# A graph network of four layers on one core: degrees taken from the tile of sums, ring blocks loaded a stage earlier, and blocks that end without GpSimd's drain

## The chip, the core and the metric

The kernel is one program on one core of a Trainium2 chip, with five engines: TensorE (PE, matmuls into PSUM), VectorE (DVE), ScalarE (ACT), GpSimd (POOL) and SyncE (SP), which here only issues transfers. The metric is the device time of one execution in microseconds (us).

## The reference, cut to what matters

There are 3125 nodes with 256 features and 50,000 edges sorted by destination. Four layers follow one another, each with a residual and a layer norm:

```python
x = layernorm(x + L0(x))   # three graph convolutions: segment_sum(h[src] * norm, dst), norm from the node degrees
x = layernorm(x + L1(x))   # attention over the edges: segment_max, exp, segment_sum
x = layernorm(x + L2(x))   # edge features through a small MLP, summed by dst, then three dense layers (256-1024-1024-256)
x = layernorm(x + L3(x))   # two attention layers
```

The degree of a node is the number of edges that end in it plus one, and `norm` is `1/sqrt(deg[src]*deg[dst])`.

## The kernel before

The nodes are cut into NB = 25 blocks of P = 125. The edges become dense tables in DRAM, one row block for each block of destinations: `a_dram` (edge counts, f16, 25 x [128, 3125], 781 KB each), `m_dram` (the same as a mask, bf16), and `e_dram` (the summed edge features of each node, and in its last column the node's degree). The program is a row of stages. Each is one `nc.Block()`: every engine runs its own list of instructions, and at the block's end all five meet in a barrier.
The stages are: windows (L99, which edges meet which block), edges (L304), the three convolutions in `stage_aggregate` (L861), `recycle` (L60 clears the semaphores, L62 is one more barrier), projection (L1157) and attention (L1338) of layer 1, `stage_aggregate` again for layer 2, the dense MLP (L1644), `recycle`, and projection and attention twice for layer 3.

In the edge stage each block of nodes is three sub-blocks of W = 42 destinations. TensorE sums one-hot products over pairs of edge tiles, ScalarE (L479) and VectorE (L410, L411) empty the sums into `a_out` and `e_out`, two sides that alternate, and VectorE (L394) makes the mask `m_out` from `a_out`, one sub-block into the next block of nodes. GpSimd stores all of it. Its `body(b, side)` (L340) waits for the emptied sums, issues three stores (L344, L346, L347), waits until they have landed, frees that side (`s_free`), loads the degree column of `e_dram` back from DRAM into `k.deg` (L351), waits for the mask, stores it (L354) and waits until that has landed (`s_mfree`). Before the first block GpSimd loads `xs` (L338). SyncE streams the edge features `ea` (L326, L334).

`stage_aggregate` reads `a_dram` through a ring of GB = 5 slots. SyncE fills the slots (L624), then loads the stage's weights (L650). VectorE first scales `xs` by `1/sqrt(deg)` and splits it into two f16 parts (L809, L815), in five groups; behind the first group it adds the identity to the first three ring slots (L1023), waiting for each slot's transfer. TensorE (L912) multiplies three ring slots by the parts, group by group. GpSimd issues the 12 loads of the later projections (L682 to L688) and has nothing more to do until the MLP.

Of the kernel before, what the change touches and what calls it, by code (L numbers as in the profile page):

```python
# [22 lines left out]
P = 125  # L23
# [186 lines left out]

def stage_edges(nc, k, eaT, ee_w1, ee_b1, x):

# [14 lines left out]
    with ExitStack() as ctx:  # L227
# [75 lines left out]

        with nc.Block() as block:  # L304
            @block.sync
            def _(sp):
# [26 lines left out]
                sp.wait_ge(s_ea, t * 16 + 16)  # L333
                sp.dma_start(ea[:, bass.ds(t % 4, 1)].rearrange("p a e -> p (a e)"), eaT[:, 0:2 * P]).then_inc(s_ea, 16)  # L334

            @block.gpsimd
            def _(pool):
                pool.dma_start(k.xs[:], x.rearrange("(b p) d -> p b d", p=P)).then_inc(s_x, 16)  # L338

                def body(b, side):  # L340
                    pool.wait_ge(s_out_a, b * SUBS + (SUBS + 2))
                    pool.wait_ge(s_out_v, b * SUBS + (SUBS + 2))
                    pool.sem_inc(s_seen, 1)
                    pool.dma_start(dram(k.a_dram, b), a_out[:, side].rearrange("p c n -> p (c n)")).then_inc(s_store, 16)  # L344
                    rows = dram(k.e_dram, b)
                    pool.dma_start(rows[0:2 * W].rearrange("(s p) d -> p s d", s=2), e_out[:, side, 0:2]).then_inc(s_store, 16)  # L346
                    pool.dma_start(rows[2 * W:P], e_out[0:P - 2 * W, side, 2]).then_inc(s_store, 16)  # L347
                    pool.wait_ge(s_store, b * 48 + 48)
                    pool.sem_inc(s_free, 1)
                    with nc.allow_non_contiguous_dma(reason="one column"):  # L350
                        pool.dma_start(col(k.deg, b), rows[:, D:D + 1]).then_inc(s_deg, 16)  # L351
                    pool.wait_ge(s_masks, b + 2)
                    pool.sem_inc(s_seen, 1)
                    pool.dma_start(dram(k.m_dram, b), m_out[:]).then_inc(s_mstore, 16)  # L354
                    pool.wait_ge(s_mstore, b * 16 + 16)
                    pool.sem_inc(s_mfree, 1)

                body(0, 0)
                with pool.Fori(0, NB // 2) as it:
                    body(it * 2 + 1, 1)  # L360
                    body(it * 2 + 2, 0)
                pool.wait_ge(s_deg, 16 * NB)
                pool.wait_ge(s_x, 16)
# [454 lines left out]

def stage_aggregate(nc, k, name, ring, passes, at_once, ahead, owns, mw=None, then=()):

# [7 lines left out]
    with ExitStack() as ctx:  # L828
# [31 lines left out]
        rows_of = er if gin else z  # L860
        with nc.Block() as block:  # L861
            @block.sync
            def _(sp):
                for i in range(GB):
                    ring.load(sp, k, i, i)
                for own in owns:
# [272 lines left out]
def stage_project(nc, k, name, mx, source, norm, pw):  # L1139

    with ExitStack() as ctx:
# [13 lines left out]
        ps_y = [k.ps[0:P, 3 + m, 0:D + 2] for m in range(3)]  # L1156
        with nc.Block() as block:  # L1157
            @block.sync
# [111 lines left out]
def stage_attention(nc, k, name, mx, finish, bias=None, out=None):  # L1270
# [12 lines left out]
    with ExitStack() as ctx:  # L1283
# [53 lines left out]

        with nc.Block() as block:  # L1338
            @block.sync
# [641 lines left out]
def program(nc, ins, outs):  # L1981
    TAKEN.clear()
    with ExitStack() as ctx:
# [12 lines left out]
        k.m_dram = nc.dram_tensor("m_dram", (NB, 128, N), BF16).ap()  # L1996
        k.e_dram = nc.dram_tensor("e_dram", (NB, P, D + 1), F32).ap()
        with ExitStack() as early:
            sbe = sb_of(nc, early)
            k.lo_iota = sbe("lo_iota", [P, PAD], F16)  # L2000
            k.low = sbe("low", [P, 2 * NPAIR], F32)
            k.windows = sbe("windows", [1, 2 * (NS + 1)], I32)
            k.t_iota = sbe("t_iota", [P, NB, W], U16)
            k.key = sbe("key", [P, 2, 2 * NPAIR], F32)
            k.dst_f = sbe("dst_f", [P, 2 * NPAIR], F32)
            k.dst_iota = sbe("dst_iota", [P, W], F32)
            k.begin = sbe("begin", [P, NS], F32)
            stage_windows(nc, k, ins["dst"], ins["srcT"], ins["dstT"])
            stage_edges(nc, k, ins["eaT"], ins["L2_gnn_ee_w1"], ins["L2_gnn_ee_b1"], ins["x"])
        p3 = Projection(nc, ctx, "p3", ins["L3_gnn_W1"], None, ins["L3_gnn_a1_src"], ins["L3_gnn_a1_dst"])  # L2010
        p4 = Projection(nc, ctx, "p4", ins["L3_gnn_W2"], None, ins["L3_gnn_a2_src"], ins["L3_gnn_a2_dst"])
        first = ExitStack()
        p1 = Projection(nc, first, "p1", ins["L1_gnn_Wv"], ins["L1_gnn_bv"], ins["L1_gnn_wq"], ins["L1_gnn_wk"],
                        ins["L1_gnn_bq"], ins["L1_gnn_bk"])
        with ExitStack() as gcn:
            sbg = sb_of(nc, gcn)
            pa, pb = sbg("parts_a", [P, NB, 2 * D], F16), sbg("parts_b", [P, NB, 2 * D], F16)
            ring = Ring(nc, gcn, "a_ring")
            owns = [Own(nc, gcn, f"g{n}", ins[f"W{n}T"], ins[f"L0_gnn_b{n}"]) for n in (1, 2, 3)]
            stage_aggregate(nc, k, "gcn", ring, [(pa, "gcn", pb), (pb, "gcn", pa), (pa, "last", None)], 3, 2, owns,  # L2020
                            then=[p1, p3, p4])
        recycle(nc)
# [57 lines left out]
```

## Time and profile before

| | |
|---|---|
| median of 3 runs | 3155.88 us (3152.77 to 3159.24) |
| profiled execution, its own time | 3155.71 us |
| its span in the trace | 3154.2 us |
| TensorE busy | 2799.9 us (89%) |
| VectorE busy | 2400.3 us (76%) |
| ScalarE busy | 1510.0 us (48%) |
| GpSimd busy | 121.6 us (4%) |
| mean granted clock of TensorE | 0.957 |

A busy share is a mean over all stages. DRAIN and semaphore instructions are not counted as busy; they stand in the rows of the engine's sequencer (POOLq, ACTq, ...). A transfer that GpSimd issues shows as a POOL row for as long as its issue takes, and the time to its landing stands apart.

### The profile page before, as it was taken

Reading aid. Unit: us, or ns where it says so; the run is one execution under the profiler, and the core shown is the slowest. Engines: PE = TensorE matmul, PEld = TensorE weight load, DVE = VectorE, ACT = ScalarE, POOL = GpSimd, SP = SyncE. Lnnn points to the kernel's source line nnn. Section 1 sums busy time; section 2 is a strip of 40 time slices with the busy share of each in tenths; the row PEclk is TensorE's granted clock in tenths of the full one; section 3 lists DMA queues with packets and bytes.
Section 4 is the critical chain, followed back from the end, with each engine's and each line's share of the span. In section 5 each row is a group of like instructions: output and inputs, shape, how many; then the busy total and the mean of one; then the engine's idle time right before and its main releaser. Section 6 shows DMA issues by size and latency. Waiting matters only on the chain. (4 is left out here: it accounts for less than half of the span.)

```text
span 3154.2 us, 53653 instructions
## 1 busy us (share of the span) xinstructions
PE 2799.9 (89%) x14076; PEld 1912.7 (61%) x14077; DVE 2400.3 (76%) x5669; ACT 1510.0 (48%) x2967; POOL 121.6 (4%) x180
## 2 busy tenths in 40 slices
PE   4999999995999999599897979999977999878887
PEld 2444444442666666487784646766755777657775
DVE  5888999995556555799977757777758888588886
ACT  1555566663111111455553236666645556455556
POOL 0000111111000000000000010000000000000001
PEclk9999999997999999799998989999988999989999
DMA  2233334444433332534205521000023332333321
GB/s 70 54 93 93 115 115 133 133 145 155 138 112 122 132 123 81 163 114 127 85 21 187 182 51 20 0 0 0 0 96 110 122 123 62 105 106 117 122 62 41
DMA packets 190297, 302.15 MB, mean 96 GB/s; under 512 B 30857, under 2 KB 166432, under 8 KB 190182
## 3 DMA queue, kind: packets, MB, share of 16 engines
q1 hardware_dynamic: 175814, 249.40, 25.7%
q0 software_dynamic: 14368, 51.37, 4.5%
q8 instruction: 54, 0.88, 0.1%
q14 instruction: 61, 0.50, 0.0%
HBM read 252.71 MB, written 47.98 MB: 95 GB/s over the span
## 5 line engine op out<-in xcount | busy, mean ns | idle before, releaser
L1576 PE MATMUL ps<-h_att,t_p 125*125 125x257 f32 x3750 | 865.0, 389 | 95.4 <-DVE t_p L1523 64.8
L1576 PEld LDWEIGHTS ps<-h_att,t_p 125*125 125x125 f32 x3750 | 704.4, 191 | 248.2 <-DVE t_p L1523 107.7
L1402 ACT ACTIVATE t_e<-t_rrow,q 125x625 f32<-125x625 f32 x375 | 303.5, 809 | 277.7 <-DVE t_p L1523 274.7
L1512 DVE TENSOR_TENSOR t_e<-t_e 125x1250 f32<-125x1250 f32 (+1 forms) x195 | 274.0, 1405 | 70.1 <-ACT t_e L1404 68.3
L1523 DVE SCALAR_TENSOR_TENSOR t_p<-t_e,m_counts 125x625 f32<-125x625 f32 x375 | 298.8, 805 | 28.1 <-PE ps L1576 16.7
L912 PE MATMUL ps<-parts_a,a_ring 125*125 125x512 f16 x1250 | 283.5, 384 | 33.6 <-DVE a_ring L1023 31.9
L1404 ACT ACTIVATE t_e<-t_rrow,q_slope 125x625 f32<-125x625 f32 x375 | 300.3, 801 | 0.0
L549 PE MATMUL ps<-marks,low_hot 125*128 125x504 f16 x1524 | 283.6, 316 | 7.1 <-DVE marks L425 6.8
L425 DVE TENSOR_SCALAR marks<-t_iota,begin,key 125x1050 f16<-125x1050 uint16 x508 | 279.4, 550 | 0.0
L556 PE MATMUL ps<-r_e,dst_hot 125*42 125x257 f32 x1016 | 273.0, 391 | 0.0
L1437 DVE SCALAR_TENSOR_TENSOR m_qmax<-m_masks,q,m_qmax 125x625 f32<-125x625 bf16 x288 | 249.5, 866 | 3.6
L912 PEld LDWEIGHTS ps<-parts_a,a_ring 125*125 125x125 f16 x1250 | 171.2, 138 | 130.1 <-DVE parts_a L815 31.6
L549 PEld LDWEIGHTS ps<-marks,low_hot 125*128 125x128 f16 x1524 | 116.5, 98 | 184.7 <-DVE marks L425 97.6
L469 ACT ACTIVATE f_hilo<-ea 128x250 f16 x255 | 105.3, 413 | 252.7 <-PE ps L531 161.7
L489 ACT ACTIVATE r_e<-ps 125x512 f32 x254 | 151.9, 598 | 53.0 <-PE ps L556 53.0
L530 PE MATMUL ps<-w_hi_e,f_hilo 128*125 128x256 f16 x510 | 136.7, 293 | 42.8 <-DVE f_hilo L402 36.4
L1724 PE MATMUL ps<-mw_hi,m_ut_hi 128*125 128x512 f16 x400 | 154.6, 387 | 11.0 <-ACT m_ut_hi L1804 10.8
L556 PEld LDWEIGHTS ps<-r_e,dst_hot 125*42 125x42 f32 x1016 | 100.4, 118 | 95.7 <-issue 46.4
L1804 ACT ACTIVATE m_ut<-ps,mw_cols 128x125 f32<-128x125 f32 x400 | 145.5, 498 | 21.1 <-PE ps L1715 21.1
L912 PE MATMUL ps<-parts_c,a_ring 125*125 125x512 f16 x625 | 141.4, 384 | 13.5 <-DVE a_ring L1023 13.5
L1724 PE MATMUL ps<-mw_lo,m_ut_hi 128*125 128x512 f16 x400 | 153.1, 383 | 0.0
L402 DVE SCALAR_TENSOR_TENSOR f_hilo<-ea,f_hilo 64x250 f16<-64x250 f16 x255 | 106.5, 418 | 55.3 <-ACT f_hilo L469 47.5
(290 smaller groups left out, 4161.4 us busy)
## 6 DMA issues: line engine op xcount, KB each, us to landing
a_ring<-a_dram SPq DMA_DIRECT2D x100, 781.2 KB, 4.4
m_masks<-m_dram SPq DMA_DIRECT2D x75, 781.2 KB, 6.0
m_counts<-a_dram SPq DMA_DIRECT2D x75, 781.2 KB, 4.6
ea<-in_eaT SPq DMA_DIRECT2D x255, 125.0 KB, 2.1
a_dram<-a_out POOLq DMA_DIRECT2D x25, 781.2 KB, 4.0
m_dram<-m_out POOLq DMA_DIRECT2D x25, 781.2 KB, 4.1
gi_staged<-in_L_gnn_w SPq DMA_DIRECT2D x10, 512.0 KB, 5.8
xs<-in_x POOLq DMA_DIRECT2D x1, 3125.0 KB, 35.5
```

The lines of the kernel that those rows point to most:

```text
L425: dve.tensor_scalar(marks[:, i], k.t_iota[:].rearrange("p c w -> p (c w)"), begin, key[:, tile[i]], ALU.add, ALU.is_equal).then_inc(s_mark ...
L489: act.activation(r[:, :, 0:D], mlp(t), ACT.Relu).then_inc(s_r, 1)
L549: mm = pe.matmul(k.ps[:, 3 * h + m, 0:(end - c) * W], low_hot[:, i, :], marks[:, i, c * W:end * W], start=(first and i == 0 and m < 2), st ...
L556: mm = pe.matmul(esum(h), dst_hot[:, i, :], r[:, i, :], start=False, stop=False, skip_group_check=True)
L912: mm = pe.matmul(k.ps[0:P, bank_of(i), :], a_ring[0:P, i, c * P:(c + 1) * P], parts[:, c, :], start=(c == 0), stop=(c == NB - 1), skip_gro ...
L1402: act.activation(e[:, m, 0, c % 2, :], rrow[:, 0].rearrange("p j n -> p (j n)"), ACT.Exp, bias=k.q[:, c:c + 1])
L1404: act.activation(e[:, m, 1, c % 2, :], rrow[:, 1].rearrange("p j n -> p (j n)"), ACT.Exp, bias=k.q_slope[:, c:c + 1]).then_inc(s_e, 1)
L1437: dve.scalar_tensor_tensor(qmax[:], chunk(masks, c), k.q[:, c:c + 1], qmax[:], ALU.add, ALU.max).then_inc(s_max, 1)
L1512: dve.tensor_tensor(x, x, e[:, m, 1, 0:many, :], ALU.max).then_inc(s_x, 1)
L1523: dve.scalar_tensor_tensor(p[:, p_slot(g, c)], e[:, m, 0, c % 2, :].rearrange("p (j n) -> p j n", j=GB), 1.0, chunk(counts, c), ALU.min, A ...
L1576: mm = pe.matmul(k.ps[0:P, j, 0:D + 1], p[:, p_slot(g, c), j, :], k.h[:, c, :], start=(c == 0), stop=(c == NB - 1))
L1724: pe.matmul(ps_m[1][:, n, :], ut_hi[:, 0, c, :], part_w[:, c, n * 512:(n + 1) * 512], start=(c == 0 and part_w is w2_hi), stop=False, skip ...
```

## The change

The change does four things.

1. The degrees go from the tile `e_out` straight to `k.deg`, in three small transfers for the three sub-blocks, instead of one that reads the degree column of `e_dram`. So GpSimd no longer waits for the stores between them and the mask's store; it waits for the stores and the degrees behind the mask's store, and frees the side there.
2. SyncE loads the first five ring slots at the end of the edge stage, behind its last `ea` load, and the aggregation of layer 0 starts with them there.
3. Nine blocks (edges, both aggregations, three projections, three attentions) end without GpSimd's DRAIN. The four other engines have their DRAIN and then a semaphore instruction of its own where before the DRAIN carried the semaphore. The blocks of the windows and of the MLP and both `recycle` calls keep GpSimd's DRAIN.
4. For that, the ring and the tiles of the projections are allocated ahead of the first stage. The tiles of the edge stage lie higher, with the same alignment.

```diff
 def stage_edges(... , ring):
-        with nc.Block() as block:
+        with nc.Block(no_gpsimd_drain=True) as block:
             @block.sync                      (end of SyncE's part)
                 sp.dma_start(ea[:, bass.ds(t % 4, 1)].rearrange("p a e -> p (a e)"), eaT[:, 0:2 * P]).then_inc(s_ea, 16)
+                sp.wait_ge(s_store, 48 * GB)
+                for i in range(GB):
+                    ring.load(sp, k, i, i)
             @block.gpsimd                    (body(b, side), once per block)
                     pool.dma_start(rows[0:2 * W].rearrange("(s p) d -> p s d", s=2), e_out[:, side, 0:2]).then_inc(s_store, 16)
                     pool.dma_start(rows[2 * W:P], e_out[0:P - 2 * W, side, 2]).then_inc(s_store, 16)
-                    pool.wait_ge(s_store, b * 48 + 48)
-                    pool.sem_inc(s_free, 1)
-                        pool.dma_start(col(k.deg, b), rows[:, D:D + 1]).then_inc(s_deg, 16)
+                        for n in range(SUBS):
+                            wide = min(W, P - n * W)
+                            pool.dma_start(col(k.deg[n * W:n * W + wide], b), e_out[0:wide, side, n, D:D + 1]).then_inc(s_deg, 16)
                     pool.wait_ge(s_masks, b + 2)
                     pool.sem_inc(s_seen, 1)
                     pool.dma_start(dram(k.m_dram, b), m_out[:]).then_inc(s_mstore, 16)
+                    pool.wait_ge(s_store, b * 48 + 48)
+                    pool.wait_ge(s_deg, b * 48 + 48)
+                    pool.sem_inc(s_free, 1)
                     pool.wait_ge(s_mstore, b * 16 + 16)
                     pool.sem_inc(s_mfree, 1)
-                pool.wait_ge(s_deg, 16 * NB)
 def stage_aggregate(... , loaded=False):
-        with nc.Block() as block:
+        with nc.Block(no_gpsimd_drain=True) as block:
-                for i in range(GB):
-                    ring.load(sp, k, i, i)
+                if not loaded:
+                    for i in range(GB):
+                        ring.load(sp, k, i, i)
 def stage_project(...):
-        with nc.Block() as block:
+        with nc.Block(no_gpsimd_drain=True) as block:
 def stage_attention(...):
-        with nc.Block() as block:
+        with nc.Block(no_gpsimd_drain=True) as block:
 def program(...):
+        p3 = Projection(...)                 (p3, p4, p1 and the ring are now allocated
+        p4 = Projection(...)                  ahead of stage_windows and stage_edges)
+        p1 = Projection(...)
+        rings = ExitStack()
+        ring = Ring(nc, rings, "a_ring")
-            stage_edges(nc, k, ins["eaT"], ins["L2_gnn_ee_w1"], ins["L2_gnn_ee_b1"], ins["x"])
+            stage_edges(nc, k, ins["eaT"], ins["L2_gnn_ee_w1"], ins["L2_gnn_ee_b1"], ins["x"], ring)
             stage_aggregate(nc, k, "gcn", ring, [(pa, "gcn", pb), (pb, "gcn", pa), (pa, "last", None)], 3, 2, owns,
-                            then=[p1, p3, p4])
+                            then=[p1, p3, p4], loaded=True)
+        rings.close()
         recycle(nc)
```

Instructions of the barriers are not among the rows below. On GpSimd, block 0 of the nodes in the edge stage (the same pattern stands in the loop for the other 24) reads before:

```order
L344 DMA a_dram<-a_out 128x3125 [waits e_out_a,e_out_v]
L346 DMA e_dram<-e_out 42x2x257
L347 DMA e_dram<-e_out 41x257
L351 DMA deg<-e_dram 125x1 [waits e_store]
L354 DMA m_dram<-m_out 128x3125 [waits e_masks]
L359 UNCONDITIONAL_BRANCH [waits e_mstore]
```

and now:

```order
L347 DMA a_dram<-a_out 128x3125 [waits e_out_a,e_out_v]
L349 DMA e_dram<-e_out 42x2x257
L350 DMA e_dram<-e_out 41x257
L354 DMA deg<-e_out 42x1 x2
L354 DMA deg<-e_out 41x1
L357 DMA m_dram<-m_out 128x3125 [waits e_masks]
L365 UNCONDITIONAL_BRANCH [waits e_store,e_deg,e_mstore]
```

The wait on `e_store` moved from ahead of the degree transfer to behind the mask's store, and one transfer became three.

On SyncE, the end of the edge stage and the start of the aggregation read before:

```order
L334 DMA ea<-in_eaT 128x250
L304 UNCONDITIONAL_BRANCH
L862 UNCONDITIONAL_BRANCH [waits barrier_Pool_Activation_PE_DVE_SP_release]
L624 DMA a_ring<-a_dram 128x3125 x5
L650 DMA g_w<-in_W1T 128x2x256
```

and now:

```order
L334 DMA ea<-in_eaT 128x250
L629 DMA a_ring<-a_dram 128x3125 [waits e_store]
L629 DMA a_ring<-a_dram 128x3125 x4
L304 UNCONDITIONAL_BRANCH
L867 UNCONDITIONAL_BRANCH [waits barrier_Pool_Activation_PE_DVE_SP_release]
L655 DMA g_w<-in_W1T 128x2x256
```

The five ring loads moved from behind the barrier to ahead of it.

## Rows read from the trace of the kernel before

**Rows 1.** first line of the page.

```profile
span 3154.2 us, 53653 instructions
```

**Rows 2.** the barrier at the edge stage's end: duration ns, start us.

```profile
L304 POOLq DRAIN  x1: 10274/10274/10274, 746.5 to 746.5; - x1
...
L304 ACTq EVENT_SEMAPHORE  x1: 17/17/17, 756.9 to 756.9; - x1
```

**Rows 3.** timeline of GpSimd (POOL): start us, us, engine, line, transfer.

```profile
726.67 0.56 POOL L354 DMA_DIRECT2D m_dram<-m_out  x1
736.07 0.55 POOL L344 DMA_DIRECT2D a_dram<-a_out  x1 [8.84 <-ACT a_out L479]
...
737.47 0.54 POOL L347 DMA_DIRECT2D e_dram<-e_out  x1
741.66 0.54 POOL L351 DMA_DIRECT2D deg<-e_dram  x1 [3.65 <-DMA e_dram<-e_out]
742.38 0.56 POOL L354 DMA_DIRECT2D m_dram<-m_out  x1 [0.18 <-issue]
```

**Rows 4.** timeline of the other engines around that barrier.

```profile
721.33 0.35 SPq L334 DMA_DIRECT2D ea<-in_eaT  x1
...
735.32 0.98 DVE L394 TENSOR_SCALAR m_out<-a_out 128x3125 bf16<-128x3125 f16 x1 [0.51 <-ACT a_out L479]
...
757.00 1.28 ACT L768 ACT_TABLE_LOAD   x1 [21.71 <-PEq L304]
```

**Rows 5.** timeline of VectorE (DVE), start of the next stage.

```profile
763.52 0.22 DVE L1023 TENSOR_TENSOR a_ring<-a_ring,ident 125x125 f16<-125x125 f16 x1
...
769.82 0.23 DVE L1023 TENSOR_TENSOR a_ring<-a_ring,ident 125x125 f16<-125x125 f16 x1 [5.36 <-DMA a_ring<-a_dram]
```

**Rows 6.** timeline of TensorE (PE), the same stretch.

```profile
763.89 3.90 PE L912 MATMUL ps<-parts_a,a_ring 125*125 125x512 f16 x10 [29.63 <-DVE a_ring L1023]
770.10 2.09 PE L912 MATMUL ps<-parts_a,a_ring 125*125 125x512 f16 x5 [2.32 <-DVE a_ring L1023]
772.90 20.71 PE L912 MATMUL ps<-parts_a,a_ring 125*125 125x512 f16 x85 [0.71 <-DVE parts_a L815]
```

**Rows 7.** stretches: engines' busy us, PEclk, DMA share, GB/s.

```profile
761.00:766.00 5.00, 2.11 (x5) 1.19 (x6) 2.96 (x4) 2.28 (x2) 3.55 (x6) 0.50 1.03 339
764.00:767.50 3.50, 3.50 (x10) 1.84 (x10) 0.23 (x1) 0.00 (x0) 0.55 (x2) 0.56 1.06 222
778.00:793.00 15.00, 15.00 (x71) 9.46 (x70) 6.32 (x16) 2.28 (x5) 0.00 (x0) 1.00 0.51 168
```

**Rows 8.** transfers issued, by tile: times, KB each, us to landing.

```profile
a_dram<-a_out POOLq DMA_DIRECT2D x25, 781.2 KB, 4.0
m_dram<-m_out POOLq DMA_DIRECT2D x25, 781.2 KB, 4.1
...
xs<-in_x POOLq DMA_DIRECT2D x1, 3125.0 KB, 35.5
...
out_x<-xs POOLq DMA_DIRECT2D x25, 125.0 KB, 2.2
e_dram<-e_out POOLq DMA_DIRECT2D x25, 84.3 KB, 3.9
...
deg<-e_dram POOLq DMA_DIRECT2D x25, 0.5 KB, 2.1
```

**Rows 9.** GpSimd's DRAIN at the aggregation's end.

```profile
L861 POOLq DRAIN  x1: 16782/16782/16782, 762.5 to 762.5; - x1
```

**Rows 10.** the same at the attention stages' ends.

```profile
L1338 POOLq DRAIN  x3: 34/34/2089, 1322.2 to 3151.9; - x3
```

**Rows 11.** the same, line 60, in the two recycles.

```profile
L60 POOLq DRAIN  x2: 196/202/207, 1268.6 to 2342.1; - x2
```

**Rows 12.** the same, line 62, in the two recycles.

```profile
L62 POOLq DRAIN  x2: 34/40/46, 1269.3 to 2343.0; - x2
```

**Rows 13.** VectorE's first instruction behind the first recycle.

```profile
1269.82 0.58 DVE L1215 MEMSET m_qmax<- 125x625 f32 x1 [1.52 <-PEq L62]
```

More of the change, by code:

```diff
@@ L208, in _, with stage_edges @@
                 mm.then_inc(s_row, 1)
-def stage_edges(nc, k, eaT, ee_w1, ee_b1, x):
+def stage_edges(nc, k, eaT, ee_w1, ee_b1, x, ring):
     SCALE = 16.0
@@ L816, in dve_group, with stage_aggregate @@
                                      ALU.mult, ALU.add).then_inc(self.s_lo, GB)
-def stage_aggregate(nc, k, name, ring, passes, at_once, ahead, owns, mw=None, then=()):
+def stage_aggregate(nc, k, name, ring, passes, at_once, ahead, owns, mw=None, then=(), loaded=False):
     gin = mw is not None
@@ L1997, in program @@
         k.e_dram = nc.dram_tensor("e_dram", (NB, P, D + 1), F32).ap()
+        p3 = Projection(nc, ctx, "p3", ins["L3_gnn_W1"], None, ins["L3_gnn_a1_src"], ins["L3_gnn_a1_dst"])
+        p4 = Projection(nc, ctx, "p4", ins["L3_gnn_W2"], None, ins["L3_gnn_a2_src"], ins["L3_gnn_a2_dst"])
+        first = ExitStack()
+        p1 = Projection(nc, first, "p1", ins["L1_gnn_Wv"], ins["L1_gnn_bv"], ins["L1_gnn_wq"], ins["L1_gnn_wk"],
+                        ins["L1_gnn_bq"], ins["L1_gnn_bk"])
+        rings = ExitStack()
+        ring = Ring(nc, rings, "a_ring")
         with ExitStack() as early:
@@ L2008, in program @@
             stage_windows(nc, k, ins["dst"], ins["srcT"], ins["dstT"])
-            stage_edges(nc, k, ins["eaT"], ins["L2_gnn_ee_w1"], ins["L2_gnn_ee_b1"], ins["x"])
[L2010 to L2014, printed above, removed]
+            stage_edges(nc, k, ins["eaT"], ins["L2_gnn_ee_w1"], ins["L2_gnn_ee_b1"], ins["x"], ring)
         with ExitStack() as gcn:
@@ L2017, in program @@
             pa, pb = sbg("parts_a", [P, NB, 2 * D], F16), sbg("parts_b", [P, NB, 2 * D], F16)
-            ring = Ring(nc, gcn, "a_ring")
             owns = [Own(nc, gcn, f"g{n}", ins[f"W{n}T"], ins[f"L0_gnn_b{n}"]) for n in (1, 2, 3)]
             stage_aggregate(nc, k, "gcn", ring, [(pa, "gcn", pb), (pb, "gcn", pa), (pa, "last", None)], 3, 2, owns,
-                            then=[p1, p3, p4])
+                            then=[p1, p3, p4], loaded=True)
+        rings.close()
         recycle(nc)
```

## The prediction

> **What bounds the kernel now.** I read the page first: TensorE is busy 89% of a span of 3154.2 us [rows 1], but that is a mean over stages, and this change touches three places between stages. So I went to the barrier of the edge stage. VectorE's last work, the mask, ends at 735.32 + 0.98 = 736.3, ScalarE's first work behind the barrier starts at 757.00 [rows 4]. For 20.7 us no engine computes, and only GpSimd's list explains it [rows 3]: three stores to 738.0, a wait for their landing to 741.66, the degree load, the mask's store at 742.38, its landing, and from 746.5 a DRAIN of 10.27 us; the release comes at 756.9 [rows 2]. Next I followed the start of the aggregation, where VectorE waits 5.36 us for the third ring slot [rows 5] and TensorE stands 2.32 and 0.71 us between its first matmuls [rows 6]. Last I looked up every other DRAIN of GpSimd, since the change takes them away in nine blocks and leaves them in the recycles [rows 9 to 12].
>
> **Part 1, degrees from the tile.** The last issue before the degrees ends at 737.47 + 0.54 = 738.01 [rows 3]. Three degree transfers at the 0.54 us of the present one end at 739.6, and with the same gap of 0.18 the mask's store starts at 739.8 in place of 742.38: 2.6 us earlier. The mask has been ready since 736.3. GpSimd's other issues there take 0.54 to 0.56 us, so a gain of 2.5 to 2.6. Before, 4.1 us passed from that issue to the DRAIN (746.5 - 742.38); now the barrier is reached at 743.9. The degree transfers (issued until 739.6, landing 2.1 us later from DRAM, 4.0 for the large store [rows 8]) are down by 743.6 at the latest, under the mask's store. In the 24 blocks before, GpSimd waits for the next sums anyway (8.84 us before the last [rows 3]), so nothing is gained or lost there. The side is freed later, behind the mask's store, but is asked for again only a block later.
>
> **Part 2, the DRAIN of the edge stage.** Without it the barrier releases when the four others are there, and they are. From 756.8, the DRAIN's end, to first work at 757.00 were 0.2 us; now first work is at 744.1. Together with part 1 that is 757.0 - 744.1 = **12.9 us** of gain (10.3 + 2.6).
>
> **Part 3, ring slots ahead.** The aggregation's first matmul stands 6.9 us behind first work (763.89 - 757.00), for VectorE's preparation, and that stays. What goes is the wait for the third slot, 3.0 us of TensorE's idle time (2.32 + 0.71 [rows 6]). But not all of it counts, since the clock changes in this stretch: 5 matmuls take 2.09 us, 0.42 each, at a granted clock near 0.5 (0.56 in that window, mostly the level of 1.2 GHz), and from 778 on 71 take 15.0 us, 0.21 each, at 1.00 (2.4 GHz) [rows 6, 7]. If the clock rises again 21 us behind first work, 13.9 us at 0.42 do 33 matmuls and the other 67 take 14.1, so the first hundred end 34.9 us behind first work, against 36.6 before (772.90 + 20.71 - 757.00): **1.7 us**. If it never fell, a hundred take 21 us, and the gain is 8.7. I take 2, near the low end, since TensorE still idles for 29.6 - 12.9 = 16.7 us before this [rows 6]. The transfers cost no slot of an engine's time.
>
> **Part 4, the other blocks.** The DRAIN behind the first aggregation is 16.8 us long but starts at 762.5, and the stage ends only ahead of 1268.6 [rows 9, 11]: removing it gains nothing by itself. Of the three in the attentions two are empty at 0.034; the third, at 3151.9, is 2.09 us and the last thing of the span [rows 10]: **2.1 us**, or 0 if the queue is cleared behind the span's end anyway. The extra semaphore instruction of each engine costs its 17 ns [rows 2] nine times: 0.2.
>
> **What the DRAIN is paid for.** This decides the sum. Two DRAINs start when everything they could wait for has landed, so their length is work, not waiting. The one at 746.5 follows 126 transfers since the last DRAIN (xs, and 25 each of a, m, deg and two e stores [rows 8]); 10.274 / 126 = 82 ns each. The one at 3151.9 follows 25 (out_x); 2.089 / 25 = 84 ns. With none since the last, it is 34 to 46 ns [rows 10, 12], and line 60's, which also resets semaphores, 0.2 [rows 11]. The length goes with the transfers issued since the last DRAIN, through zero. The long waits between blocks did not clear them. So what the edge stage leaves undone waits for GpSimd's next DRAIN, and that stands in the first recycle, behind the barrier: everyone waits there, VectorE's first instruction behind it stands at 1269.82 [rows 13]. It would find 1 + 7 x 25 + 12 = 188 transfers: 188 x 82 ns = 15.4 us. Counting rows moved instead of transfers fits as well: 15,775 rows before (128 + 84 + 41 + 125 + 128 for a block, 3125 for xs) give 0.65 ns each, out_x with 3125 rows 0.67; the recycle would find 15,775 + 1,911 = 17,686, or 11.5 us. I take the middle, **13.5 us** of cost.
>
> The Trainium skill (DMA: Bandwidth & Descriptors, SWDGE vs HWDGE vs iDMA) says that for GpSimd's transfers software writes a pair of descriptors for each piece moved into rings in SBUF. By that rule the count by rows is the right one, the cost 11.5 and the gain 2 us larger than by the middle; the two DRAIN rows allow both.
>
> **The sum.** 12.9 + 2.0 + 2.1 = 17.0 gained, 13.5 + 0.2 = 13.7 lost: 3.3 us faster. Against the profiled execution's own 3155.7 us (0.2 under the median of 3155.9, and 1.5 over its span) that is **3152.4 us**. That is under the 0.2% (6.3 us) which a measurement of this kernel can tell from no change.
>
> **Rivals.**
> A, the forecast: the DRAIN is moved, not removed. For it speak the two lengths through zero. With its bounds (cost 11.5 to 15.4, part 3 from 1.7 to 8.7, the end 0 to 2.1) it runs from 3156.7 (-14.6 + 15.6) to 3143.7 (-23.7 + 11.7): 62%, of which 16 points are faster by over 0.2%, 3 slower.
> B, the DRAIN is really gone: line 60's or 62's DRAIN finds nothing, because a DRAIN's length belongs to the block's end and not to what came before. For it speaks only that both recycle DRAINs are short; but before each of them the block's own DRAIN has just run. Then 3155.7 - 16.8 = 3138.9 us, 0.5% faster: 28%.
> C, the ring loads collide with the last stores. They start at 721.7 [rows 4], 4.0 MB, and beside them the mask store of the block before the last is issued (726.67 [rows 3]). VectorE's last mask, at 735.3, waits for that store's landing, and GpSimd's last mask store waits for the mask. At the 222 GB/s of the mixed stretch at 764 [rows 7] the 4.8 MB are there at 722 + 21.6 = 743.6, the last mask comes 8.3 us later and its store is issued at 744.9 in place of 739.8: 5.1 us lost. At the 339 GB/s of 761 to 766 [rows 7] they are there at 722 + 14.2 = 736.2, 0.9 us late, and since both kinds move rows of 6250 bytes and the 222 stretch holds many small ones, that is the nearer row. It decides from 735.3 on. With A's cost at 15.4 and nothing at the end it gives 3155.7 - 12.9 - 1.7 + 5.1 + 15.6 = 3161.8, **slower than before**: 10%, of which 6 points are slower by over 0.2%.
>
> The Trainium skill (DMA: Bandwidth & Descriptors, Issuing engines are not separate DMA queues) says that transfers of all issuing engines run on the same 16 DMA engines and interleave. By this rule SyncE's queue gives no cover, and C's collision is as real as if GpSimd had issued the loads.
>
> **How the numbers follow.** The time is A's. The range reaches from 3137, just under B, to 3159, over A's worst case and into C; what is outside is the clock's best case under B and C's full price. A's own range is 3143 to 3157. Faster: 16 of A and 27 of B, 0.43. Slower: 3 of A and 6 of C, 0.09. The rest 0.48.
>
> **What would show it.** Right: no DRAIN of GpSimd at the edge stage's end, first work there near 744; the L912 matmuls of the opening without the 2.32 us gap; in the first recycle a GpSimd DRAIN (line 60 or 62) of 11 to 16 us; the second recycle as before; the span ending 2 us after the last store. Wrong: a recycle DRAIN still under 1 us (B), or the last mask (L394) later than 736 (C), or any edge block slower than before, which would mean that freeing the side later or two more transfers per block are felt.

## Result: 22.6 us faster, and the profile after

| | before | after |
|---|---|---|
| median of the runs | 3155.95 us (4 runs, 3152.77 to 3159.24) | 3133.39 us (4 runs, 3132.64 to 3133.99) |
| ratio | | 0.9929, 95% interval 0.9914 to 0.9943 |
| profiled execution: time, span | 3155.71, 3154.2 | 3133.99, 3132.4 |

The forecast was 3152.4 us with a range of 3137 to 3159: the gain is 22.6 us between the medians and 21.7 between the two profiled executions, more than six times the 3.3 us forecast, and the time lies outside the range. I go through the same places in the same order. The page first, against [rows 1]:

```profile
span 3132.4 us, 53751 instructions
```

The timeline of GpSimd at the edge stage's end, to be held against [rows 3]:

```profile
735.54 0.55 POOL L347 DMA_DIRECT2D a_dram<-a_out  x1 [9.61 <-ACT a_out L484]
...
737.39 1.61 POOL L354 DMA_DIRECT2D deg<-e_out  x3
739.22 0.56 POOL L357 DMA_DIRECT2D m_dram<-m_out  x1 [0.22 <-issue]
744.01 0.73 POOL L687 DMA_DIRECT2D p_w<-in_L_gnn_Wv  x1 [4.22 <-POOLq L304]
```

The three degree transfers follow the stores at once, and the mask's store starts at 739.22 in place of 742.38. In GpSimd's sequencer there is no DRAIN at this line any more [rows 2]. Its semaphore instructions, the second of which releases the barrier, stand at 743.3 and 743.4, 4.1 us behind that store's issue, which is its landing:

```profile
L304 POOLq EVENT_SEMAPHORE  x2: 17/17/17, 743.3 to 743.4; - x2
```

The other engines around that barrier, as in [rows 4]:

```profile
721.09 3.68 SPq L629 DMA_DIRECT2D a_ring<-a_dram  x5
...
734.70 0.98 DVE L399 TENSOR_SCALAR m_out<-a_out 128x3125 bf16<-128x3125 f16 x1 [0.51 <-ACT a_out L484]
...
743.51 1.28 ACT L773 ACT_TABLE_LOAD   x1 [8.84 <-PEq L304]
```

First work came at 757.00 and comes at 743.51: 13.5 us earlier. The last mask starts at 734.70, before 735.32, so 0.6 of this lies ahead of the change's place. With the ring loads running from 721.1 it did not get later. In the experiments below that leave this part of the edge stage alone it starts anywhere from 732.7 to 734.8, so I make nothing of the 0.6; the stretch from the last mask's start to first work is the better measure, and it went from 21.7 to 8.8 us. The start of the aggregation, as in [rows 5, 6]:

```profile
750.02 0.49 DVE L1029 TENSOR_TENSOR a_ring<-a_ring,ident 125x125 f16<-125x125 f16 x3
...
750.38 23.67 PE L918 MATMUL ps<-parts_a,a_ring 125*125 125x512 f16 x100 [16.75 <-DVE a_ring L1029]
```

The three identities have no wait between them, and the hundred matmuls run in one piece of 23.67 us. Before, they took 29.72 (763.89 to 793.61). The stretches of this opening (columns as in [rows 7]):

```profile
752.00:754.00 2.00, 2.00 (x6) 1.10 (x5) 1.97 (x2) 1.21 (x1) 0.00 (x0) 0.50 0.99 151
754.00:756.00 2.00, 2.00 (x11) 1.17 (x10) 2.00 (x2) 1.13 (x1) 0.00 (x0) 0.94 1.04 212
...
758.00:774.00 16.00, 16.00 (x77) 10.13 (x75) 6.67 (x16) 2.73 (x5) 0.00 (x0) 1.00 0.45 160
```

The granted clock rises from 0.50 to 1.00 near 754, 10.6 us behind first work, with TensorE busy without a wait since 750.38, and stays there to the end of these stretches. Now the recycles and the DRAIN behind them in the MLP's preparation, against [rows 11, 12]:

```profile
L60 POOLq DRAIN  x2: 196/202/207, 1249.0 to 2322.3; - x2
...
L62 POOLq DRAIN  x2: 34/42/49, 1249.7 to 2323.2; - x2
...
L1654 POOLq DRAIN  x1: 261/261/261, 1826.3 to 1826.3; - x1
```

The last of these stands behind a short memset of GpSimd's. In the kernel before it was the same:

```profile
L1648 POOLq DRAIN  x1: 266/266/266, 1846.1 to 1846.1; - x1
```

The first recycle was to show 11 to 16 us. It shows 0.2 and under 0.05, as before, and VectorE goes on 1.2 us after the recycle begins, as in [rows 13]:

```profile
1250.25 0.58 DVE L1221 MEMSET m_qmax<- 125x625 f32 x1 [1.59 <-PEq L62]
```

The two executions' offset tells where the 21.8 us of span came from: 13.5 at first work, 19.6 at the first recycle (1268.6 and 1249.0), 19.8 at the second (2342.1 and 2322.3), 21.8 at the end. So 13.5 come from the barrier, 6.1 from the opening of the aggregation, 0.2 from all the long stages between, 2.0 from the last DRAIN.

### The profile page after: what moved, and what is told of

It reads as the page before. It is cut to its first block and busy times, and to the rows that moved or that the text cites. A ratio compares the mean times of both kernels' runs of the same rounds, so it can differ in the third digit from the quotient of the medians.

```text
span 3132.4 us, 53751 instructions
## 1 busy us (share of the span) xinstructions
PE 2795.1 (89%) x14076; PEld 1910.9 (61%) x14077; DVE 2398.9 (77%) x5669; ACT 1510.0 (48%) x2967; POOL 144.7 (5%) x230
```

## Experiments

"The changed kernel" is the one whose profile is shown above. The experiments ran in four groups on three chips; the kernel before took 3157.3 to 3160.4 us in them (medians). Over all groups its runs spread by 11 us, so that a ratio is uncertain by up to 0.17% or some 5 us, and differences of 2 to 6 us between variants are judged by their traces; times stand beside.

**The changed kernel again.** No edit.

> The changed kernel unchanged, on the chip of the experiments, so that they can be compared with it: the run with the DRAIN back took 3139.4, the one with the ring loads back 3140.4. If the DRAIN of 4.1 us costs its length and the ring loads 6.1 to 6.8 us, the changed kernel takes 3133.6 to 3135.3 here. A value near 3139 would mean that neither was worth anything on this chip.

Measured: 3134.51 us (4 runs, 3133.5 to 3135.0), ratio 0.9927 (0.9911 to 0.9944). It was another chip than that of the two runs named, but the result is repeated: first work at 741.7, the hundredth matmul ends 30.1 us later (30.5 in the profile above).

**The DRAIN put back in the edge stage.** Line 304 alone.

```diff
-        with nc.Block(no_gpsimd_drain=True) as block:
+        with nc.Block() as block:
```

> The changed kernel with GpSimd's DRAIN put back at the end of the edge stage and nowhere else. It tells what the DRAIN alone cost, and what its length counts: between the windows stage's DRAIN and this one the changed kernel issues 176 transfers where the kernel before issued 126, but moves the same number of rows. By the count of transfers (82 ns each) it lasts 14.4 us, by rows (0.65 ns each) 10.3, and if the length belongs to the block's end or to the last few transfers, 10.3 too. First work of the aggregation moves from 743.5 to 753.8 by the last two, to 757.9 by the first. The whole kernel should be slower than the changed one by the DRAIN's length and by nothing else: 3143.7 us, or 3147.8 by the count. If the late first work also gives the clock back its fall, or if the ring slots being there is worth less this way, the total differs from the DRAIN's length by a few us.

Measured: 3139.39 us (3137.8 to 3144.8), ratio 0.9938 (0.9921 to 0.9955); 5.6 more than the 3133.83 (one run) of the same group's kernel with its DRAIN where nobody waits (below). GpSimd's DRAIN:

```profile
L304 POOLq DRAIN  x1: 4147/4147/4147, 743.7 to 743.7; - x1
```

Neither 10.3 nor 14.4, but 4.1 us. By 82 ns each that is 50 transfers and not 176; 126 are missing. So the degrees' two extra transfers in each block had an effect that no step of mine contained: with them the DRAIN got shorter. From the last mask's start to first work this kernel takes 13.4 us, 4.5 more than the changed kernel's 8.8, which is the DRAIN and little else; the opening takes another 0.8, and what is left of the 5.6 is within what single runs differ by.

**A ladder of DRAINs in the edge stage.**

```diff
                 body(0, 0)
-                with pool.Fori(0, NB // 2) as it:
-                    body(it * 2 + 1, 1)
-                    body(it * 2 + 2, 0)
                 pool.wait_ge(s_x, 16)
+                pool.drain()
+                for first, end in ((0, 1), (1, 3), (3, 7), (7, NB // 2)):
+                    with pool.Fori(first, end) as it:
+                        body(it * 2 + 1, 1)
+                        body(it * 2 + 2, 0)
+                    pool.drain()
+                pool.drain()
```

> The changed kernel with a DRAIN of GpSimd put into the edge stage behind blocks 0, 2, 6, 14 and 24, each when all transfers have landed, and a second one straight behind the last. GpSimd waits some 8 us for every next block, so the time hardly moves but for the last one. Transfers since the DRAIN before: 8, 14, 28, 56, 70, 0. If the length goes with the transfers since the last DRAIN (82 ns each): 0.66, 1.1, 2.3, 4.6, 5.7, 0.04 us. If it goes with something that the last few transfers leave behind and that fades with time: five equal lengths and then 0.04. If it belongs to a block's end and not to the instruction in a body: all six under 0.3 us.

Measured: 3143.04 us, one run. Its DRAINs (line, times, duration ns least/median/most, start), for 8, 14, 28, 70 and 0 transfers; the one for 56 is left out, it took 4623 ns:

```profile
L366 POOLq DRAIN  x1: 717/717/717, 189.4 to 189.4; - x1
...
L371 POOLq DRAIN  x1: 1194/1194/1194, 270.6 to 270.6; - x1
...
L371 POOLq DRAIN  x1: 2337/2337/2337, 387.4 to 387.4; - x1
...
L371 POOLq DRAIN  x1: 5767/5767/5767, 743.1 to 743.1; - x1
...
L372 POOLq DRAIN  x1: 46/46/46, 748.9 to 748.9; - x1
```

From 14 to 70 transfers the length grows by 4573 ns, 81.7 each, and through zero: 46 ns for none, 46 + 28 x 81.7 = 2334 for 28, where 2337 stand. The first decides between transfers and rows: its 8 transfers hold xs with 3125 rows, 3631 rows in all, which by 0.65 ns a row would be 2.4 us. It took 0.72. The length counts transfers, whatever their size. The two lengths of the kernel before fit as well: 2089 ns by this for the 25 stores of `out_x`, where 2089 stand, and 10,340 for the 126 of the edge stage, where 10,274 do. The time of this run is 9.2 us over the 3133.83 of its group; 5.8 of that is the last long DRAIN, which stands ahead of the barrier, and one run does not place the rest.

**Where the 126 went.** I call a transfer open when it has landed and no DRAIN has come since. In the changed kernel's trace, the loop's e stores follow each other without a gap in every block but block 18. GpSimd's timeline there:

```profile
633.89 0.66 POOL L349 DMA_DIRECT2D e_dram<-e_out  x1
637.54 0.83 POOL L350 DMA_DIRECT2D e_dram<-e_out  x1 [3.00 <-issue]
```

The gap of 3.0 us stands in front of the 130th transfer since the last DRAIN (xs, 18 blocks of seven, this block's a and first e store). The run with the DRAIN back has the same gap, 2.98 us; the ladder, which never has more than 70 open, has none. Taken with the 50 that the DRAIN then found, 126 were cleared there, which by the gap of 3.0 us is an estimate of 24 ns each, while GpSimd would have waited some 9 us for the next sums anyway. The kernel before issued exactly 126 in this stage and never came to that point.

**The edge DRAIN alone taken from the kernel before.** Line 304, and no other block.

```diff
-        with nc.Block() as block:
+        with nc.Block(no_gpsimd_drain=True) as block:
```

> The kernel before with one edit: the edge stage's block ends without GpSimd's DRAIN. Everything else as before, the other DRAINs too. 126 transfers since the last DRAIN stay undone; GpSimd then issues twelve loads, and the aggregation's block has its DRAIN behind them, off the path. By the law of 82 ns for each transfer that has landed, that DRAIN has 138 transfers to clear (11.3 us) or, if an issue clears the queue once about 128 are open as in the changed kernel's block 18, one of the twelve loads shows a gap of about 3 us and the DRAIN is short. First work of the aggregation 10.3 us earlier than before, the end of the kernel too: 10.3 us off the 3157.3 to 3160.4 of the kernel before on this chip, 3147.0 to 3150.1. Rival: if the earlier loads and matmuls collide, less.

Measured: 3149.19 us (7 runs), against 3159.58 of the kernel before in the same job: 10.4 less, ratio 0.9967 (0.9956 to 0.9978). That fits the DRAIN's 10.3 with nothing paid later; the interval is 7 to 14 us. GpSimd's timeline in the aggregation, and its DRAIN there:

```profile
750.49 0.55 POOL L684 DMA_DIRECT2D p_wqk<-in_L_gnn_wk  x1
753.56 0.54 POOL L686 DMA_DIRECT2D p_bias<-in_L_gnn_bv  x1 [2.53 <-issue]
...
L861 POOLq DRAIN  x1: 15412/15412/15412, 757.2 to 757.2; - x1
```

126 + 3 = 129 are issued, and the 130th waits 2.53 us: the same place in the count as in the changed kernel, though not in rows (16,287 moved by then here, 12,445 there). The DRAIN behind the loads still lasts 15.4 us, so my "the DRAIN is short" was wrong: with loads in flight it lies over their landing as well, and off the path. For that reason it does not tell how many transfers were open.

**DRAINs straight behind the barrier, and behind the loads.**

```diff
                 def _(pool):
+                    pool.drain()
                     for projection in then:
                         projection.load(pool)
+                    pool.wait_ge(s_agg[0], 10)
+                    pool.drain()
```

> The changed kernel with a DRAIN as the first instruction of GpSimd in the aggregation, straight behind the edge stage's barrier, and a second one after the twelve loads of the projections, once the tenth sum is done. No other engine waits for either. If what the edge stage leaves undone is still there behind the barrier, the first lasts 10.3 (rows) to 14.4 us (transfers); if the length belongs to the end of the block that issued the transfers, it lasts under 0.3 us. The second: 12 transfers, 1.0 us by the count, 0.04 us if idle time clears the queue or if nothing is cleared by a DRAIN in a body. The loads of the projections start as much later as the first DRAIN lasts; they are needed only much later, so the time stays at 3133.4 us within 1 us, unless their place beside other transfers matters.

Measured: 3133.83 us, one run.

```profile
L906 POOLq DRAIN  x1: 4147/4147/4147, 742.5 to 742.5; - x1
...
L910 POOLq DRAIN  x1: 1022/1022/1022, 817.3 to 817.3; - x1
```

The first took the same 4147 ns behind the barrier as ahead of it, so a barrier clears nothing. The second took the 12 loads: 46 + 12 x 81.7 = 1026. And 4.1 us of DRAIN on an engine that nobody waits for cost nothing.

**One DRAIN just ahead of the recycle.** It waits for the last of the 75 sums.

```diff
                     for projection in then:
                         projection.load(pool)
+                    pool.wait_ge(s_agg[2], NB)
+                    pool.drain()
```

> The changed kernel with one DRAIN of GpSimd in the aggregation, behind the last of its 75 sums, some 470 us after the last transfer landed and some 8 us ahead of the recycle. 50 transfers are left from the edge stage by the DRAIN of 4147 ns, and 12 loads follow. If what is left stays until some DRAIN takes it, it lasts 62 x 82 ns = 5.1 us, and the recycle's DRAINs, which found nothing to do in the changed kernel, are then of a kind that takes nothing. If it fades in hundreds of microseconds of waiting, it lasts under 0.1 us. The time stays within 2 us of the changed kernel's.

Measured: 3134.79 us, one run.

```profile
L909 POOLq DRAIN  x1: 5127/5127/5127, 1236.7 to 1236.7; - x1
```

(5127 - 46) / 81.7 = 62: the 50 and the 12. All of them are there 10 us ahead of the recycle, after some 470 us of idle time.

**Bursts and waits.** `burst` issues 20 transfers of one column each and waits until they have landed.

```diff
+                    pool.wait_ge(s_agg[0], 5)
+                    pool.drain()
+                    burst(20); pool.drain()
+                    burst(20); pool.wait_ge(s_agg[0], 25); pool.drain()
+                    burst(20); pool.wait_ge(s_agg[2], 5); pool.drain()
```

> The changed kernel with three bursts of 20 transfers of 0.5 KB by GpSimd in the aggregation, each into an own column of a tile that nobody reads, and four DRAINs: one behind the fifth sum (62 transfers before it: 5.1 us), one straight behind the first burst's landing, one over 100 us after the second's, one some 200 us after the third's. If nothing fades: 5.1, then 1.7 us three times. If it fades with idle time: 1.7, then less, then 0.04. The time stays that of the changed kernel within 2 us, since GpSimd has nothing else to do.

Measured: 3132.22 us, one run. The first, second and fourth DRAIN (the third took 1671 ns):

```profile
L922 POOLq DRAIN  x1: 5127/5127/5127, 784.6 to 784.6; - x1
...
L924 POOLq DRAIN  x1: 1680/1680/1680, 803.4 to 803.4; - x1
...
L930 POOLq DRAIN  x1: 1671/1671/1671, 1112.2 to 1112.2; - x1
```

62, then 20 each time, whether straight behind the landing or some 190 us after it. Nothing fades.

**40 transfers ahead of the recycle, with no DRAIN.**

```diff
+                    pool.wait_ge(s_agg[2], 15)
+                    for j in range(40):
+                        pool.dma_start(dump[:, j:j + 1], k.e_dram[0][:, D:D + 1]).then_inc(s_dump, 16)
+                    pool.wait_ge(s_dump, 640)
```

> The changed kernel with 40 transfers of 0.5 KB by GpSimd behind the fifteenth sum of the aggregation's third pass, some 60 us before the recycle, and no DRAIN until the recycle. If a DRAIN of the recycle takes what is there, as the prediction assumed, lines 60 or 62 show 3.3 us (40 x 82 ns) or, with the 62 from before, 8.4 us, and the time grows by as much. If the recycle's DRAINs are of a kind that takes nothing, or the queue is emptied at the block's end in another way, both stay at 0.2 and 0.04 us and the time is the changed kernel's.

Measured: 3133.56 us, one run. GpSimd's burst, and its DRAINs in the recycles:

```profile
1176.37 20.91 POOL L914 DMA_DIRECT2D gcn_dump_tile<-e_dram  x40 [426.17 <-PE ps L926]
...
L60 POOLq DRAIN  x2: 204/206/207, 1248.5 to 2321.8; - x2
...
L62 POOLq DRAIN  x2: 34/42/49, 1249.2 to 2322.7; - x2
```

50 + 12 + 40 = 102 transfers are open by the law that held in every run so far, 8.4 us of an ordinary DRAIN, and the recycle pays 0.2. The instruction behind line 60's DRAIN, which clears the semaphores, took no longer either: 484 and 608 ns in the two recycles, 483 and 608 in the changed kernel.

**Ring loads back behind the barrier.** SyncE's list in the edge stage, and the aggregation's call.

```diff
-                sp.wait_ge(s_store, 48 * GB)
-                for i in range(GB):
-                    ring.load(sp, k, i, i)
...
-                            then=[p1, p3, p4], loaded=True)
+                            then=[p1, p3, p4])
```

> The changed kernel with the first five ring slots loaded where they were before, behind the barrier. The opening of the aggregation gained 6.1 us between first work and the hundredth matmul, and the prediction had 2. Theory: the waits for the ring slots cost 3.0 us of idle time and, because TensorE stands still while it waits, a second stretch at the low clock, some 3 us more; then this kernel is slower than the changed one by about 6.1 us, 3139.5 us, and shows two stretches at a granted clock of 0.50, before and behind the 2 us wait. Rival: the 6.1 us come from something else of the change (the other blocks, the loads of the projections lying differently); then it is slower by 3.0 us or less and the granted clock rises once.

Measured: 3140.42 us (3137.7 to 3141.4), ratio 0.9937 (0.9920 to 0.9954); 6.6 more than the 3133.83 (one run) of its group. TensorE's timeline, and two of its stretches:

```profile
748.46 4.50 PE L915 MATMUL ps<-parts_a,a_ring 125*125 125x512 f16 x10 [16.98 <-DVE a_ring L1026]
754.67 1.29 PE L915 MATMUL ps<-parts_a,a_ring 125*125 125x512 f16 x5 [1.72 <-DVE a_ring L1026]
757.47 21.55 PE L915 MATMUL ps<-parts_a,a_ring 125*125 125x512 f16 x85 [1.50 <-DVE parts_a L817]
```

```profile
754.00:756.00 2.00, 1.29 (x5) 0.60 (x5) 1.61 (x3) 0.00 (x0) 0.00 (x0) 1.00 0.80 313
758.00:762.00 4.00, 4.00 (x11) 2.23 (x10) 3.96 (x4) 1.37 (x2) 0.00 (x0) 0.50 1.03 335
```

From 748.46 to 779.02 the hundred matmuls take 30.56 us, 6.9 more than the changed kernel's 23.67; 3.22 of them are waits. Between the waits the clock is at 1.00, behind them at 0.50 for a second time. The rival (3.0 us or less, one rise) fell.

**The last block's stores by SyncE.** GpSimd issues only the degrees there.

```diff
+                sp.dma_start(dram(k.a_dram, last), ...).then_inc(s_last, 16)
+                sp.dma_start(rows[0:2 * W]..., e_out[:, 0, 0:2]).then_inc(s_last, 16)
+                sp.wait_ge(s_masks, last + 2)
+                sp.dma_start(dram(k.m_dram, last), m_out[:]).then_inc(s_last, 16)
+                sp.dma_start(rows[2 * W:P], ...).then_inc(s_last, 16)
```

> The changed kernel with the last block's work split between two queues: SyncE issues its a store, first e store, mask store and second e store (it is idle there behind the ring loads), and GpSimd only its three degree transfers. In the changed kernel GpSimd's seven issues run from 735.5 to 739.8 and the mask's store, issued last at 739.2, lands 4.1 us later; that ends the stage. Here the mask's store is issued by 736.7 at the latest and lands at 740.8, the degrees land at 739.2. First work at 740.9 in place of 743.5: 2.6 us less, 3131.9 us against the 3134.5 of the changed kernel on this chip. Rival: stores that SyncE issues lie longer than 4.1 us, or the four land together by bandwidth (1.8 MB at 400 GB/s are 4.5 us from 735.6, 740.1, so that is no bound): then first work stays at 743 and the time too. GpSimd waits past that with nothing behind it.

Measured: 3138.81 us (5 runs, 3137.2 to 3140.2), ratio 0.9936 (0.9922 to 0.9949): some 4 us slower than the changed kernel. Of that the trace shows 2.4 us at this barrier; in the profiled execution a further 3.4 lie between the two recycles, where the kernels are the same. Timeline, and three stretches:

```profile
723.85 3.07 SPq L649 DMA_DIRECT2D a_ring<-a_dram  x5
...
733.97 0.98 DVE L419 TENSOR_SCALAR m_out<-a_out 128x3125 bf16<-128x3125 f16 x1 [0.51 <-ACT a_out L504]
...
734.98 0.34 SPq L346 DMA_DIRECT2D m_dram<-m_out  x1
...
745.19 1.28 ACT L793 ACT_TABLE_LOAD   x1 [11.25 <-PEq L305]
```

```profile
738.00:740.00 2.00, 0.00 (x0) 0.00 (x0) 0.00 (x0) 0.00 (x0) 0.00 (x0) 0.50 1.01 401
740.00:742.00 2.00, 0.00 (x0) 0.00 (x0) 0.00 (x0) 0.00 (x0) 0.00 (x0) 0.50 0.93 350
742.00:744.00 2.00, 0.00 (x0) 0.00 (x0) 0.00 (x0) 0.00 (x0) 0.00 (x0) 0.50 0.07 23
```

The mask's store is issued 0.03 us behind the mask's end (734.95), where GpSimd's came 3.5 us behind it (739.22 against 735.68). Yet first work stands 11.2 us behind the mask's start and not 8.8. The stores stand in one queue behind 3.9 MB of ring loads issued from 723.85 on, and the transfer engines are busy at 401 GB/s in 738 to 740. The Trainium skill (DMA: Bandwidth & Descriptors, Two DMAs through the same engine are not ordered) says that within one queue of one transfer engine descriptors start in order. This run fits that: the mask's store was issued at 734.98, and the last rows of 6250 bytes end at 742.52.

A second cost stands behind them. From 742 to 744 the engines move 23 GB/s at a share of 0.07, about one engine of 16. The trace's packets there are the last e store: 41 rows of 1028 bytes, one after another, 55 ns each, from 741.83 to 744.07. The barrier is released behind them.

**Three ring slots ahead, alone and with that split.**

```diff
-                for i in range(GB):
+                for i in range(3):
                     ring.load(sp, k, i, i)
...
-                if not loaded:
-                    for i in range(GB):
-                        ring.load(sp, k, i, i)
+                for i in range(3 if loaded else 0, GB):
+                    ring.load(sp, k, i, i)
```

> The changed kernel with only the first three ring slots loaded in the edge stage, the fourth and fifth behind the barrier. The opening multiplies three slots together for 75 matmuls and touches the fourth some 18 us after its first matmul, so the two late loads are hidden. If the changed kernel's 3.9 MB of ring loads do not hold up the last block's stores, this takes the same 3134.5 us, first work 7.9 us behind the last a store's issue as before. If they do (between 736 and 740 the last stores still share the transfer engines with ring slots), first work comes up to 2 us earlier after the last a store. If the ring loads of slots four and five collide with those of the projections and weights, the hundredth matmul ends later than 31 us behind first work.

> Both edits: the last block's four stores issued by SyncE, its three degree transfers by GpSimd, and only three ring slots ahead. With five slots ahead that split lost 4.3 us: from 726 to 742 the transfer engines were full at 400 to 434 GB/s, SyncE's stores stood behind its own ring loads and the barrier was released 11.2 us behind their issue. My reading is that the ring loads in front of them in the queue were the cause. Then with 2.3 MB ahead they are done by about 732, the mask's store issued at 735.0 lands near 739.3, and first work is 5.6 us behind the a store's issue where the changed kernel has 7.9: 3132.2 us. Rival: SyncE's stores are slower by themselves; then it is again some 11 us behind, and the time near 3138.

Measured: 3135.08 us (5 runs, 3133.9 to 3137.4) alone and 3135.67 (5 runs, 3134.1 to 3139.1) with the split, both ratio 0.9922 (0.9908 to 0.9936). Neither can be told from the changed kernel. Alone, first work stands 9.2 us behind the last mask's start, no earlier than with five slots ahead (8.8 to 9.7 us in the traces of such kernels without a DRAIN ahead of the barrier). So the five ring loads do not hold up GpSimd's stores. The timeline with the split:

```profile
726.32 1.41 SPq L649 DMA_DIRECT2D a_ring<-a_dram  x3
...
736.38 0.98 DVE L419 TENSOR_SCALAR m_out<-a_out 128x3125 bf16<-128x3125 f16 x1 [0.51 <-ACT a_out L504]
...
738.05 1.25 SPq L347 DMA_DIRECT2D e_dram<-e_out  x1
745.99 1.28 ACT L793 ACT_TABLE_LOAD   x1 [9.63 <-PEq L305]
```

9.6 us behind the mask's start: 1.6 better than with five slots in front, and no better than with GpSimd's own stores. The packets tell why. The last rows of 6250 bytes, by the order of issue the mask's, end 6.0 us behind the mask's start, where they take 8.6 with the split and five slots in front and 7.7 in the changed kernel. So the ring loads in front were part of the loss, and the gain that was expected is there for the large store. But the 41 rows of the last e store again come one after another behind it, until 744.88, 2.5 us later, and that takes the gain away. By GpSimd the rows of the e stores go in larger packets beside the others and are down by 739.8, ahead of the mask's. No version beat the changed kernel.

## Why the prediction was wrong, step by step

**Part 1, degrees from the tile: right.** Forecast was 2.6 us earlier for the mask's store. 742.38 - 739.22 is 3.2, of which 0.5 is the earlier start of the block's first store (736.07 and 735.54). Freeing the side later is not felt.

**Part 2, the edge stage's DRAIN: right.** 10.3 and 2.6 made 12.9; 13.5 were measured with the earlier mask, and 12.9 from the last mask's start to first work. The run in which the kernel before loses this DRAIN alone gave 10.4.

**"What the DRAIN is paid for": half right, and the step that failed.** The law was right, 82 ns for each transfer since the last DRAIN and through zero, and it counts transfers: the rows that I let pull the price from 15.4 down to 13.5 play no part. The Trainium skill (DMA: Bandwidth & Descriptors, SWDGE vs HWDGE vs iDMA), which says that software writes descriptors for each piece, had seemed to speak for rows; whatever the writing costs, the DRAIN's 0.72 us for 3631 rows does not go by pieces. What failed is the conclusion "so what the edge stage leaves undone waits for GpSimd's next DRAIN, and that stands in the first recycle". It missed twice. An issue clears the queue by itself: ahead of the 130th open transfer GpSimd stood 3.0 us and 126 were gone, in a place where it had time. And the other 62, which do wait for hundreds of microseconds and through a barrier, cost nothing in the recycle, even when they were 102. The 13.5 us of the sum were 0.

What in the recycle lets them go was not isolated. They are there 10 us ahead of it (5127 ns), no ordinary DRAIN stands between, the barrier between is of the kind that cleared nothing behind the edge stage (4147 ns on either side of it), and the next ordinary DRAIN behind it, line 1654 at 1826.3, takes 261 ns, no more than the 266 of the kernel before or than in the run in which the queue had been cleared ahead of the recycle (261 too). So they go in line 60's DRAIN, which also resets semaphores, or in the clearing of the semaphores behind it. I had taken this DRAIN for one of the same kind because it stood under the same name with 0.2 us. But before, it always ran behind a block's own DRAIN: that row could not tell a DRAIN that clears cheaply from one with nothing to clear. I had even written this as the weakness of rival B's evidence, and did not count it against my own.

**Part 3, ring slots ahead: right in kind, undersized.** 2 us of a bound of 1.7 to 8.7 were taken; 6.1 were measured. It has two equal parts: 3.03 us of waits (2.32 + 0.71), and 26.70 us of matmuls in [rows 6] against 23.67 now, 3.03 by the clock. "If the clock rises again 21 us behind first work" was the mis-sized term. I had taken one low stretch from two wide windows, 764 to 767.5 and 778 to 793. The narrow windows of the kernel before show two:

```profile
764.00:766.00 2.00, 2.00 (x5) 1.05 (x6) 0.23 (x1) 0.00 (x0) 0.55 (x2) 0.50 1.03 267
766.00:768.00 2.00, 1.79 (x6) 0.80 (x4) 0.00 (x0) 0.00 (x0) 0.00 (x0) 0.74 0.96 149
768.00:770.00 2.00, 0.00 (x0) 0.00 (x0) 0.18 (x2) 0.00 (x0) 0.00 (x0) 1.00 0.94 272
...
772.00:776.00 4.00, 3.29 (x9) 1.72 (x9) 3.93 (x4) 2.02 (x2) 0.00 (x0) 0.50 0.99 366
```

The clock was at 1.00 already at 768 to 770, behind the first ten matmuls and during the wait, and then at 0.50 once more from 772 to 776. The wait for the slot brought the second low stretch, and the wait is what the change removes. So the right reading was 3.0 for the waits and nearly all of the second low stretch besides, and it could have been had from the trace of before. The run with the ring loads back shows both again, and costs 6.9 us in this stretch.

**Part 4, the other blocks: right.** 2.0 us at the end for 2.1. The cost of the extra semaphore instructions, put at 0.2, can't be seen: the long stages between the first recycle and the last store gained 0.2 in place of losing it.

**The rivals.** A, at 62%, fell with its cost. B's time of 3138.9 was 5.5 us off, the nearest of the three, and 4.1 of that is the opening, which was mis-sized for all. Its outcome came true, the recycle's DRAINs find nothing; its reason did not: a DRAIN's length does belong to what came before, so B was near for a wrong reason. C did not happen: the last mask started at 734.7, and first work came 8.8 us behind it. Loads did hold up stores in the experiment that put the last stores into SyncE's queue behind them, though the mask was not late there either (733.97).

The sum again, from what was measured: 13.5 + 6.1 + 0.2 + 2.0 = 21.8 us of span. Against the forecast of 3.3 that is 13.5 for the debt that nobody collected, 4.1 for the opening, 0.6 for the earlier mask and some tenths.

## What to carry to other kernels

A DRAIN of GpSimd at a block's end costs some 82 ns for every transfer that GpSimd issued since the last one, so count its transfers, not its bytes, and where nothing needs that DRAIN, leave it out; but look for what clears the queue otherwise (an issue, the next DRAIN, another instruction), with a DRAIN put in ahead and behind, before you book it as gained or as merely moved. A row in which something is cheap proves nothing about the case in which it has work to do, if in that row it never had any. And when TensorE waits for microseconds between its first matmuls, read the granted clock in windows as narrow as the waits: here waits of 3.0 us in all cost another 3.0 in clock, and 3.2 another 3.7 in the run with the ring loads back.

## What the runs showed of the hardware that was not expected

- GpSimd's DRAIN took 46 ns + 81.7 ns for each landed transfer that was open. That meets the DRAINs with 12, 14, 20, 25, 28, 50, 56, 62, 70 and 126 within 1%, that with 8 within 3%. The length was the same in a body and at a block's end, and no shorter after 190 or 470 us of idle time.
- Ahead of the 130th transfer since the last DRAIN, GpSimd's issue stood 2.5 to 3.0 us in the changed kernel, the one with its DRAIN back, and the edit of the kernel before, at the same count though not at the same number of rows. Wherever a DRAIN was put behind it in the changed kernel, it found 126 fewer.
- The recycle's DRAIN, with 62 or 102 transfers open by that count, took 0.2 us, and the open ones were gone behind it. Whether by this DRAIN or by the clearing of semaphores behind it is open.
- Stores that SyncE issued behind its own 3.9 MB of loads released the barrier 11.2 us behind the last mask's start, where GpSimd's, whose mask store was issued 3.5 us later behind the mask's end, did so after 8.8.
- A store of 41 rows of 1028 bytes issued by SyncE moved its rows one after another, 2.2 and 2.4 us in the two runs with the split, and was the last to land; by GpSimd it was not.
